# Order of loads, rotary keys and memsets in the projection stage of an attention and feed-forward layer

### Which function is being tuned?

```python
c_q = x @ W_DQ;  c_kv = x @ W_DKV                     # x: 2048 x 1024 a core, latents 256 wide
Qc = heads(c_q @ W_UQ);  Qr = rope(heads(c_q @ W_QR))  # 16 heads, 64 + 32 wide
Kc = heads(c_kv @ W_UK); Kr = rope(x @ W_KR)           # rotary key shared by all heads
V = heads(c_kv @ W_UV)
scores = clip([Qc, Qr] @ [Kc, Kr].T, -80, 80)          # causal
attn = softmax(scores / sqrt(96)) @ V
x = layernorm(x + attn @ W_O)
h = gelu(qat_lora_linear(x, W_fc, ...))                # weights rounded to 8 bits, FF 4096
x = layernorm(x + qat_lora_linear(h, W_proj, ...))
```

### What does the change do?

x's second block is loaded as four quarters with a semaphore each, ahead of the rotary key weights and the two rotary tables, instead of as one piece behind them. The matmuls on that block wait for the quarter that they read. The rotary keys of the first block are computed behind the latents of the second block, in front of its own rotary keys. The four memsets of the zero rows move from VectorE's start to behind the first block's rotary keys.

```diff
+    d_xq = [sem("d_xq_%d" % i) for i in range(4)]
...
         if stage == "A":
-            groups += [("kv", nb, 0), ("kv", nb, 1), ("q", nb, 0), ("q", nb, 1), ("kr", nb, 0)]
+            groups += [("kv", nb, 0), ("kv", nb, 1), ("q", nb, 0), ("q", nb, 1)]
+            if nb:
+                groups += [("kr", 0, 0)] * (nb == 1) + [("kr", nb, 0)]
             continue
...
         load(WDQ[:, :], wDQ[:, :], d_w["dq"])
+        for i in range(4):
+            o = 4096 + 1024 * i
+            load(XA[:, o:o + 1024], xP[:, o:o + 1024], d_xq[i])
         load(WKR[:, :], wKR[:, :], d_w["kr"])
         load(RC[0:32, :], ropeC[:, :], d_w["rc"])
         load(RDm[0:32, :], ropeD[:, :], d_w["rd"])
-        load(XA[:, 4096:8192], xP[:, 4096:8192], d_x1[0])
...
-                if nb:
+                if nb > 1:
                     e.wait_ge(d_x1[nb - 1], 16)
                 for i in range(8):
                     if nb == 0 and i % 2 == 0:
                         e.wait_ge(d_x0[i // 2], 16)
+                    if nb == 1 and i % 2 == 0:
+                        e.wait_ge(d_xq[i // 2], 16)
...
         e.memset(ONES[:, :], 1.0).then_inc(s_ones, 1)
-        for b in range(2):
-            e.memset(QK[b][0:32, 2048:4096], 0.0).then_inc(s_zero, 1)
-            e.memset(QK[b][0:32, 6144:8192], 0.0).then_inc(s_zero, 1)
...
                 e.tensor_add(KRt[0:32, tok], RT[0][0:32, :], RT[1][0:32, :]).then_inc(s_kro, 1)
+                if nb == 0:
+                    for b in range(2):
+                        e.memset(QK[b][0:32, 2048:4096], 0.0).then_inc(s_zero, 1)
+                        e.memset(QK[b][0:32, 6144:8192], 0.0).then_inc(s_zero, 1)
```

### Where does the old version spend its time?

The page is one execution under the profiler, slowest core; times in us unless marked ns, Lnnn a source line. Parts: engine busy times, 40 slices in busy tenths (PEclk is TensorE's granted clock), DMA queues, the critical chain, the costliest instruction groups (busy, mean ns, idle before and its releaser), DMA issues.

```text
span 986.6 us, 23885 instructions; the slowest of 8 cores (983.4 to 986.6 us)
## 1 busy us (share of the span) xinstructions
PE 934.9 (95%) x8172; PEld 650.9 (66%) x8172; DVE 552.5 (56%) x1161; ACT 604.2 (61%) x1005; POOL 65.7 (7%) x113
## 2 busy tenths in 40 slices
PE   4899999999999998999999999999999999999995
PEld 1343555555555555443787888888888888888884
DVE  4449888887999997789995024042240422404214
ACT  1347999999999999788532443524435244352442
POOL 4000111111222211100000000000000000000000
PEclk9999999999999999999999999999999999999998
DMA  9931555555788859853483001010010000101002
GB/s 130 169 108 45 162 170 160 147 166 156 231 246 231 251 163 314 223 206 109 171 274 112 2 12 34 1 34 12 12 33 2 33 13 12 33 2 34 12 12 76
DMA packets 44548, 106.43 MB, mean 108 GB/s; under 512 B 6480, under 2 KB 22096, under 8 KB 44048
## 3 DMA queue, kind: packets, MB, share of 16 engines
q0 software_dynamic: 15504, 52.96, 21.0%
q1 hardware_dynamic: 28928, 51.94, 16.8%
HBM read 97.54 MB, written 8.39 MB: 107 GB/s over the span
## 4 chain that ended last, share of the span: by engine, by line
PE 73%; ACT 10%; issue 6%; DVE 6%; DMA 4%; POOL 0%; ACTq 0%; DVEq 0%; SPq 0%; POOLq 0%
PE RING L850 18%; PE RING L825 13%; PE RING L654 11%; PE OB L825 5%; PE DEN L697 5%; PE OB L689 4%; ACT PT L943 3%; PE DEN L825 2%; DMA XA<-xP 2%; PE RING L667 2%; PE RING L610 2%; PE RING L636 2%; ACT HH L1003 2%; PE RING L770 1%; DMA STG<-wPRr 1%
## 5 line engine op out<-in xcount | busy, mean ns | idle before, releaser
L850 PE MATMUL RING<-HH,RTP 128*128 128x256 bf16 x1952 | 225.0, 273 | 2.6 <-ACT HH L1003 2.6
L943 ACT ACTIVATE PT<-RING 128x1024 bf16<-128x1024 f32 (+1 forms) x227 | 216.7, 1010 | 3.5 <-PE RING L654 2.0
L850 PEld LDWEIGHTS RING<-HH,RTP 128*128 128x128 bf16 x1952 | 189.6, 98 | 31.8 <-issue 9.7
L654 PE MATMUL RING<-QK 96*64 96x512 bf16 (+7 forms) x1280 | 199.7, 351 | 8.4 <-DVE QKS L1170 1.1
L825 PE MATMUL RING<-XA,RTF 128*128 128x256 bf16 x1376 | 160.1, 273 | 0.4 <-ACT HH L1003 0.4
L654 PEld LDWEIGHTS RING<-QK 96*64 96x64 bf16 (+1 forms) x1280 | 85.2, 108 | 104.7 <-issue 81.0
L825 PEld LDWEIGHTS RING<-XA,RTF 128*128 128x128 bf16 x1376 | 132.0, 98 | 21.3 <-issue 5.1
L1003 ACT ACTIVATE HH<-RING,BFCS,SML 128x256 bf16<-128x256 f32 x172 | 84.0, 572 | 88.8 <-PE RING L836 45.1
L1189 DVE TENSOR_SCALAR PT<-PT 128x1024 bf16<-128x1024 bf16 (+3 forms) x288 | 106.1, 378 | 31.1 <-ACT PT L943 23.9
L697 PE MATMUL DEN<-PT,ONES 128*64 128x512 bf16 (+3 forms) x640 | 114.2, 346 | 2.9 <-ACT RD L897 2.9
L689 PE MATMUL OB<-PT,VP 128*64 128x512 bf16 (+3 forms) x640 | 114.0, 346 | 0.5 <-DVE PT L1189 0.4
(11 more groups left out here) (202 smaller groups left out, 1110.2 us busy)
## 6 DMA issues: line engine op xcount, KB each, us to landing
STG<-wFCr POOLq DMA_DIRECT2D x32, 512.0 KB, 4.4
STG<-wPRr POOLq DMA_DIRECT2D x32, 512.0 KB, 5.6
QX<-wFCr SPq DMA_DIRECT2D x20, 512.0 KB, 6.1
STG<-wPRr SPq DMA_DIRECT2D x20, 512.0 KB, 5.1
XR<-xP POOLq DMA_DIRECT2D x16, 512.0 KB, 7.8
QK<-QKS SPq DMA_DIRECT2D x112, 64.0 KB, 3.5
out<-OST SPq DMA_DIRECT2D x56, 128.0 KB, 1.9
STG<-wFCr SPq DMA_DIRECT2D x12, 512.0 KB, 8.6
```

The costliest lines, as they stand in the source:

```text
L654: mm = e.matmul(BK[ring(j, half)][64 * hf:64 * hf + 64, at:at + ext], KH[c % 2][i][0:rows, 128 * kt + 64 * hf:128 * kt + 64 * hf + 64], QH ...
L850: e.matmul(dnb(t, dc), RTP[dc][:, 128 * f:128 * f + 128], HH[:, TC * f:TC * f + TC], start=(f == 0), stop=False)
L943: e.activation(heads2(pt, 0, ext), heads2(RING[:, 512 * lo:512 * lo + 1024], 0, ext), AF.Exp, scale=ISQ).then_inc(s_exp, 1)
```

### How fast was the old version?

| | us |
|---|---|
| three timed executions | 988.41, 1062.44, 1071.36 |
| the profiled execution's own time | 988.17 |
| span of its slowest core (the eight: 983.4 to 986.6) | 986.6 |
| PE busy (TensorE matmuls) | 934.9 (95%) |
| DVE busy (VectorE) | 552.5 (56%) |
| ACT busy (ScalarE) | 604.2 (61%) |
| POOL busy (GpSimd) | 65.7 (7%) |

### What was expected?

It took TensorE to set the pace before the scores and to bound scores and feed-forward, so nothing later gives time back. 988.4 + 4.3 (later latents) + about 1 was given as 993.5 us, range 989.5 to 997.5.

### Faster or slower?

The edit cost 1.1% of the run time.

| | before | after |
|---|---|---|
| median of the timed executions, us | 988.29 | 996.66 |
| ratio to before, 95% interval | | 1.0113 [1.0064, 1.0163] |

The change makes the kernel 8.4 us slower, by the medians 0.85%.

What follows compares the result with a forecast made beforehand.

Steps and rivals of the forecast that it cites:

- the way of the loss: Second block's stage: memsets run to about 44.5 us, TensorE does seven groups to 39, then waits for eviction near 45.9.
- the term for the delay: Third block's latents: start near 51.0 us instead of 46.65, 4.3 us later, as TensorE follows VectorE.
- what the earlier loads give back: x's second block: last quarter lands near 26.7 us, the stage ends near 35.9 instead of 39.5, 3 to 4 us gained.
- the clock's price: TensorE after seven idle microseconds: slow matmuls come back, 1.7 us more; the sum holds about 1.
- the pace behind the wait: Groups before the third block's latents: VectorE takes 1.93 us per pair of query groups, TensorE follows; bank free near 50.9.
- The way to the other side: Memsets much faster than at the start, or TensorE not waiting for the second keys' eviction: loads' gain stays, 985 us.

### Why the prediction had the cause right and the size too small

**The cause, and the measured outcome.** The change made the kernel slower, from 988.29 to 996.66 us, because four memsets of 2.14 us each stand on VectorE between the rotary keys of two blocks whose matmuls TensorE now makes one directly after the other. On core 0 the second keys' PSUM bank (the part of TensorE's output memory that they were written to) comes free at 46.37 us, against 39.12 before. TensorE runs seven groups ahead, then waits 7.47 us for it. With the memsets alone put back at the start the changed kernel took 986.88 us, 0.999 of before; with half of them put back the wait was 3.19 us and the time 993.32.

**Right: the way of the loss.** The prediction said that VectorE would reach the second keys at about 44.5 us (core 0: 44.99), that TensorE would do seven groups and stop at about 39 us (38.66 + 0.59 = 39.25), and that the eviction near 45.9 us would release it (46.37, the end of the second multiplication at 45.69 + 0.68). It also took the memsets to be as long here as at the start. They were, four times 2.14 us.

**Wrong: the term for the delay, 4.3 us, which the rows of core 0 put at 9.2.** The prediction took the start of the third block's latents as 46.65 us before and 51.0 after. Both ends were off, for the three reasons that follow.

**Wrong: what the earlier loads give back, taken as 3 to 4 us, was 1 to 1.5.** The second block's stage, its latents and rotary keys, was to end near 35.9 us instead of 39.5. The new end was right: between 34.3 and 36.1 us on cores 0 to 3. The old end was not. 39.5 was read on core 7, the slowest, and on the other seven cores that stage ended between 35.8 and 37.5. Core 7 had a dip of the clock that they had not. Its stretches of the kernel before:

```profile
28.00:31.00 3.00, 2.02 (x8) 0.92 (x9) 0.20 (x1) 0.00 (x0) 0.00 (x0) 0.86 1.03 171
31.00:33.00 2.00, 2.00 (x7) 0.67 (x5) 0.00 (x0) 0.59 (x1) 0.00 (x0) 0.50 1.05 180
```

Core 0, before the change, took the same sixteen matmuls at the full rate after nearly the same wait:

```profile
28.66 3.61 PE L610 MATMUL RING<-XA,WDKV 128*128 128x512 bf16 x16 [2.49 <-DMA XA<-xP]
...
44.64 3.61 PE L610 MATMUL OB<-XA,WDKV 128*128 128x512 bf16 x16
```

So the baseline of the third block's latents, 46.65 us in the prediction, is 44.64 on core 0 and between 42.94 and 44.64 on all cores but core 7. Of the forecast gain 1.7 us (5.30 against 3.61) were a dip of one core in one execution, and could not be won on the others. With loads and late keys changed and the memsets at the start, the kernel took 986.88 us against 987.90 for the one before beside it, a gain of 1 us. With core 0's baseline the predicted start of the latents at 51.0 would have meant a delay of 6.4 us, not 4.3.

**Wrong: the clock's price and the pace behind the wait.** The prediction named 1.7 us for slow matmuls behind the idle time, but put "about 1" into its sum and gave no reason; its terms, 988.4 + 4.3 + 1, make 993.7 and not the 993.5 that it prints. And it let the nine groups behind the wait follow VectorE, with the latents at 51.0. They started at 53.82 on core 0, and not because of VectorE, which had freed the bank of those latents at 51.53 (50.84 + 0.69):

```profile
50.84 0.69 DVE L1099 TENSOR_TENSOR RT<-OB,RC 128x512 bf16<-128x512 f32 x1
```

The granted clock of TensorE was 0.50 in the first 4 us from 46, the lower of its two levels (1.2 GHz), and 0.66 in the next 4 us, so the groups took 7.09 us (between 6.37 and 7.13 on cores 0 to 3). With the wait filled by matmuls the clock stayed at 1.00 and they took 5.15 us. The low clock thus cost 1.9 us on core 0, and the step that failed is that TensorE would keep up with VectorE. The Trainium skill, page "TensorE: Matmul & The Clock Gate", section "What's actually happening", has the idle array clocked down to 1.2 GHz; this trace agrees, with two matmuls of 512 columns in 1.01 us behind the wait and 0.59 ahead of it.

**The sum again, by core 0.** Second keys' matmuls done: 37.5 to 36.1 us, 1.4 gained. From there to the third block's latents: 7.1 us before, 17.8 after, 10.6 lost. Of these 10.6 the filled wait gives back 1.9, the rest is TensorE held by VectorE. Net 9.2 us (44.64 to 53.82) on this core; the median of the time rose by 8.4. Set against the predicted 4.3, these 9.2 hold 2.0 us more by the baseline (46.65 against 44.64), 1.9 by the clock, and 0.9 by which the keys' eviction and the steps behind it came later than forecast.

**The way to the other side did not happen.** It was that the memsets take much less time in their new place, or that TensorE doesn't wait for the second keys. Both are answered by the rows: 1.76 us busy and 0.38 idle for each memset, and the wait's releaser is line 1087, the second keys.

**Not tried.** Two of the memsets (4.28 us) could stand behind the last query group of the first block, where VectorE idled 6.34 us before the change; all four (8.56 us) would not fit there. Or they could be halved in elements. The Trainium skill, page "VectorE: DVE Perf Modes", section "Zero memsets can be issued as uint32 (trn2)", puts a memset at one cycle per element whatever the type, so that zeros written as 32-bit words need half the elements. The four memsets here have one shape alone, 2048 elements of bf16 in 2.14 us from start to start, and no run here shows the 32-bit form.

### What carries over to other kernels?

Work that is free at an engine's idle start can be expensive anywhere else: before moving it, look at what that engine owes to others right behind it, and how many groups the other engine can run ahead (here seven, some 3 us) before the debt stops it. The same 8.5 us of memsets cost nothing where VectorE's next input came some 9 us behind the first keys' eviction, and 9.8 us of the kernel's time (986.88 to 996.66) where it came almost at once.

Read the baseline on more cores than the slowest: a clock dip that one core had once is in its row, and a gain worked out against that row will not be there on the others.

### What did the runs show of the hardware?

The clock does not answer to the length of the wait alone. After a wait of 2.49 us core 0 of the kernel before took its sixteen matmuls at the full rate, in 3.61 us, and with only the memsets moved core 1 did so after 2.77 us. After 2.79 us core 7 of the kernel before took them in 5.30 us: it began at a granted clock of 1.00, and stood at 0.50 from 30.5 to 33.5 us, although it had not stopped since 28.98. With two memsets behind the keys all eight cores waited 3.19 us; the two matmuls that followed took 1.01 us on three of them, 0.59 on four and 0.80 on one.

What the low clock costs behind a wait differs more from core to core than with the wait's length. The nine groups took between 5.70 and 7.28 us after 3.19 us of idle time, between 6.37 and 7.13 on cores 0 to 3 after 7.47 us, and 5.15 to 5.19 us where matmuls had filled the wait.
